# Bilinear interaction on eight cores: the order of the input reads, all w chunks ahead of the x tiles

## What was changed

The loop that issued w0, x0, w1, x1, x2, x3, w2 to w7 is replaced by two loops: w0 to w7, then x0 to x3. The same transfers go to the same buffers with the same semaphores; nothing else differs.

```diff
@@ -188,12 +188,10 @@
             def load_w(c):
                 sp.dma_start(w_raw[c % W_RAWS][:, :], w[c, :, :]).then_inc(raw_loaded[c % W_RAWS], 16)
 
-            for n in range(TILES):
-                if n < VECTOR_SPLITS:
-                    load_w(n)
-                load_x(n)
-            for c in range(VECTOR_SPLITS, W_RAWS):
+            for c in range(CHUNKS):
                 load_w(c)
+            for t in range(TILES):
+                load_x(t)
 
             for s in range(STEPS):
                 c, t = divmod(s, TILES)
```

## The computation

```python
# x: (2048, 32, 64) fp32, W: (496, 64, 64) fp32, one matrix for each pair of fields i < j
i_idx, j_idx = jnp.triu_indices(32, k=1)
proj = jnp.einsum('bpd,pde->bpe', x[:, i_idx, :], W)
y = proj * x[:, j_idx, :]          # (2048, 496, 64)
```

## The kernel as it stood

| | |
|---|---|
| time, median of 3 runs | 126.97 us (126.84 to 127.22) |
| profiled execution: its own time, its span on the slowest core | 127.4 us, 125.6 us |
| spans of the eight cores | 122.2 to 125.6 us |
| busy: PE, DVE, ACT, POOL | 88.6, 83.5, 84.7, 54.3 us |
| mean granted TensorE clock, core 2 | 0.928 |
| DMA queue 1 | 40.77 MB, 95.3% of 16 engines' span |
| read, written | 8.26 MB, 32.51 MB |
| w read, each of 8 | 496 KB, median 19.6 us from issue to landing |
| x read, each of 4 | 1024 KB, median 13.4 us |
| store, each of 32 | 992 KB, median 11.1 us |

### Its profile

The page is one execution under the profiler, slowest core; times in us unless marked ns, Lnnn a source line. Parts: engine busy times, 40 slices in busy tenths (PEclk is TensorE's granted clock), DMA queues, the critical chain, the costliest instruction groups (busy, mean ns, idle before and its releaser), DMA issues.

```text
span 125.6 us, 1576 instructions; the slowest of 8 cores (122.2 to 125.6 us)
## 1 busy us (share of the span) xinstructions
PE 88.6 (71%) x492; PEld 76.9 (61%) x492; DVE 83.5 (67%) x131; ACT 84.7 (67%) x160; POOL 54.3 (43%) x62
## 2 busy tenths in 40 slices
PE   0002669888999599969949995999499959991000
PEld 0001358667998499959948994899399948770000
DVE  0070585777999369969982899599539986995000
ACT  4334932859999779989996899799948995500000
POOL 2002032370279808882994478467926672000000
PEclk9999999999999769999995899999859999999755
DMA  2989999999999999999999999999999999999950
GB/s 40 317 260 314 329 329 302 349 360 430 387 331 339 344 351 346 351 336 354 331 354 336 354 349 351 354 339 354 349 351 354 346 341 351 346 344 356 351 210 23
DMA packets 6344, 40.86 MB, mean 325 GB/s; under 512 B 704, under 2 KB 704, under 8 KB 5824
## 3 DMA queue, kind: packets, MB, share of 16 engines
q1 hardware_dynamic: 6336, 40.77, 95.3%
HBM read 8.26 MB, written 32.51 MB: 325 GB/s over the span
## 4 chain that ended last, share of the span: by engine, by line
PE 54%; ACT 14%; issue 8%; DMA 6%; DVE 4%; POOL 3%; DVEq 0%; SPq 0%; POOLq 0%; ACTq 0%
PE slot L326 43%; PE turn_bank L310 12%; DMA x_sb<-x 6%; DVE stage L368 4%; ACT xT L270 3%; ACT w_sb L280 3%; ACT xT L269 3%; ACT xT L267 2%; POOL x_parts L221 2%; ACT x_parts L257 2%; POOL w_sb L231 1%; DVEq L107 0%; SPq L189 0%; POOLq L230 0%; ACTq L264 0%
## 5 line engine op out<-in xcount | busy, mean ns | idle before, releaser
L368 DVE TENSOR_TENSOR stage<-slot,x_sb 128x928 f32<-128x928 f32 (+16 forms) x124 | 78.0, 685 | 19.6 <-PE slot L326 18.3
L326 PE MATMUL slot<-w_sb,xT 128*128 128x512 f32 (+9 forms) x368 | 79.8, 364 | 12.4 <-issue 6.0
L326 PEld LDWEIGHTS slot<-w_sb,xT 128*128 128x128 f32 x368 | 61.8, 205 | 20.6 <-issue 8.5
L231 POOL TENSOR_TENSOR w_sb<-w_raw,w_sb 64x864 fp32r<-64x864 f32 (+23 forms) x24 | 30.0, 1248 | 21.9 <-issue 15.0
L221 POOL TENSOR_TENSOR x_parts<-x_sb,x_parts 128x256 f32<-128x256 f32 x32 | 23.7, 745 | 27.3 <-ACT x_parts L257 25.9
L310 PE MATMUL turn_bank<-ident,x_parts 128*128 128x128 f32 x124 | 21.3, 300 | 12.4 <-POOL x_parts L221 12.3
L267 ACT CAST xT<-turn_bank 128x512 fp32r<-128x512 f32 (+1 forms) x32 | 18.2, 569 | 16.9 <-PE turn_bank L310 16.9
L310 PEld LDWEIGHTS turn_bank<-ident,x_parts 128*128 128x128 f32 x124 | 16.0, 154 | 15.5 <-issue 10.6
L280 ACT CAST w_sb<-w_raw 64x992 fp32r<-64x992 f32 (+30 forms) x31 | 19.0, 618 | 3.7 <-DMA w_raw<-w 3.1
L269 ACT CAST xT<-turn_bank 64x512 fp32r<-64x512 f32 (+1 forms) x32 | 18.2, 570 | 0.4
L270 ACT CAST xT<-turn_bank 64x512 fp32r<-64x512 f32 (+1 forms) x32 | 18.1, 565 | 0.4
## 6 DMA issues: line engine op xcount, KB each, us to landing
out<-stage SPq DMA_DIRECT2D x32, 992.0 KB, 11.1
x_sb<-x SPq DMA_DIRECT2D x4, 1024.0 KB, 13.4
w_raw<-w SPq DMA_DIRECT2D x8, 496.0 KB, 19.6
```

The source lines that it names most:

```text
L231: nc.gpsimd.tensor_tensor(low, raw, high.bitcast(fp32), ALU.subtract).then_inc(w_lo_by_pool, 1)
L326: done = nc.tensor.matmul(slot[number % SLOTS][:, m * BANK + lo:m * BANK + hi], stacked[:, h, r:r + ROWS], w_sb[c % W_CHUNKS][:, a + lo:a ...
L368: done = nc.vector.tensor_tensor(stage[:, s % STAGES, a:b].rearrange("b (p e) -> b p e", e=E), slot[number % SLOTS][:, m * BANK:m * BANK + ...
```

## Measured

The edit cost 5.9% of the run time.

The kernel takes 134.43 us (median of 4 runs, 134.04 to 135.51) where the kernel before took 127.09 us on the same chip (126.84 to 127.43): a ratio of 1.0588, 95% interval 1.0535 to 1.0641, or 7.3 us slower. The forecast was 129.1 us, with a range up to 131.8.

What follows compares the result with a forecast made beforehand. The prediction took DMA traffic (40.8 MB) to bound the kernel; +1.0 to +2.0 us from the two bounds and some 0.5 us for gaps made about +2.2 us, so 129.1 us, range 127.4 to 131.8.

Steps and rivals of the forecast that it cites:

- the sign: For the whole kernel's time: slower, given a chance of 0.82, against 0.12 for the same and 0.06 for faster.
- the shape with two bounds: At the kernel's end: stores ending near 122.6 us plus small gaps, or compute giving 123.5; together +1.0 to +2.0 us.
- the size of the compute's lateness: From step 3 on: PE and VectorE run 5.5 to 6 us late, as later steps have no spare pace.
- Tile 0 was put at 20 us: Start of the kernel: x tile 0, landed at 9.1 us before, lands about 11 us later at about 320 GB/s.
- Steps 0 to 3 were expected to catch up: Early steps: first products near 24 us, w splits done by then, step 3 near 32.5 us where it was 26.9.
- bound by compute: At the kernel's end: VectorE's end at 114.1 + 5.8 = 119.9 us, plus issue and one store, gives 123.5.
- the bound by traffic: At the kernel's end: reads end near 28.5 us, 32 stores take 94 us, ending near 122.6; before, traffic ended near 121.5.
- 1.7 us for the lost overlap of reads and stores: Between 25 and 35 us: reads and stores together moved about 0.6 MB more than otherwise; losing this was called certain.
- 0.5 us for gaps at the starts of chunks: At chunk starts: PE waits, with the queued stores nearly used up, leave gaps costing some 0.5 us.

## Looking back

### Why the prediction was wrong

**The main cause of the 7.3 us.** The whole chain of compute hangs on x tile 0, and with all w chunks ahead of it ScalarE starts on that tile at 22.0 us instead of 9.15 on the slowest core (20.0 to 22.0 for 8.5 to 9.8 over the eight). Everything behind it, up to the last store's issue, moved by the same 12.8 us (114.7 to 127.5 us). In the kernel before, stores were queued at the end, 10.9 us from the last store's issue to the end of the span. After, that stretch is 6.1 us. The queue thus hid 4.8 us, and the rest was paid. With stores of half the size, which leave no such queue, the same change cost 11.9 us (120.63 to 132.53 us, one run each). With only four w chunks ahead, 5.7 us of lateness cost 0.5 us by the ratio of the medians (1.6 by the spans).

**Right: the sign, and the shape with two bounds.** The prediction said that the kernel before is bound by its traffic, that the compute runs several us ahead of it, and that the time is the later of the traffic's end and the compute's end plus one store. The orders of reads with whole stores (5.7 us late: +0.5 us; 12.8 us late: +7.3 us) and the half stores bear the shape out.

**Wrong, the main step: the size of the compute's lateness, 5.5 to 6 us forecast, 12.8 measured.** Two terms of it failed.

- Tile 0 was put at 20 us, from the bytes ahead of it at about 320 GB/s; on the slowest core it came at 22.0. That is 2 us of the error. The earliest of the eight cores had it at 20.0, but the slowest sets the time, and it had it latest.
- Steps 0 to 3 were expected to catch up. The prediction let step 3 start 12.5 us after tile 0 (at 32.5 us), as the splits of w chunk 1 would be done by then and only the landing of the last tile would hold it. It took 17.7 us (39.71 - 22.00), exactly as before (26.86 - 9.15). This is 5.2 us of the error. The splits of chunk 1 were not done. In this kernel they took 2.4 us on ScalarE from 25.73 us on. They stand behind tile 0's split and copies in ScalarE's program, so they wait for tile 0 although their data landed early. With the splits put ahead of tile 0, step 3 started 14.65 us after it, the last store was issued 3.4 us earlier, and the kernel took 131.89 us instead of 134.43. The 2.1 us left (14.65 against 12.5) is the loop from step to step. In that run steps 1, 2 and 3 started 4.2, 3.3 and 3.3 us behind the step before, with no wait for their tiles; the forecast had 8.5 us for the three (24 to 32.5). The loop runs through the split, GpSimd's subtraction, TensorE's transposes and ScalarE's copies, and the forecast had no term for it.

A misread row goes with this. The forecast put the first products of the kernel before at 17.7 us and let the splits of w hold them. They started at 12.91 us, right behind the copies of tile 0; what starts at 17.66 is TensorE's next ten products, behind the transposes of step 1:

```profile
12.91 2.02 PE L326 MATMUL slot<-w_sb,xT 128*128 128x512 f32 x4 [1.54 <-ACT xT L270]
...
16.76 0.90 PE L310 MATMUL turn_bank<-ident,x_parts 128*128 128x128 f32 x3 [1.82 <-POOL x_parts L221]
```

The prediction's bound by compute was VectorE's end, 114.1 us, plus the lateness, plus 3.6 us for issue and one store, set against the traffic's end at 121.5. With 12.8 us in place of 5.8 it gives 130.5, or +9.0 us, where 7.3 were measured (8.0 by the spans). So the lateness accounts for the miss, and the bound itself is 1 to 2 us too high; why is not taken apart here.

**Slips in the sums, without weight in the outcome.** 32 stores of 2.9 us are 93 us and not 94, so the bound by traffic would have moved by nothing instead of 1.1 us. Three more tiles of 1.05 MB at 320 GB/s behind tile 0 at 20 us land at 30 and not at 28.5; in the trace the reads ended near 30, and ScalarE waited for none of these tiles.

**Not borne out: 1.7 us for the lost overlap of reads and stores.** It was called certain, from slices of 360 to 430 GB/s in which both ran. It belongs to the bound by traffic, and after the change that bound is not the one that holds: a slice near 32 us moves 0 GB/s, and later ones dip to 121 and 188. Whether the overlap has a price of its own where traffic does bind was not tried. The 0.5 us for gaps at the starts of chunks did not appear either: from the start of step 3 to VectorE's last piece it is 85.3 us before and after.

**How it could have been seen.** The chain of waits of before shows the copies of tile 0, then ScalarE's split of w, then the split of tile 1, one behind the other on one engine (start us, us, what):

```profile
9.15 0.41 ACT x_parts L257
...
12.39 0.47 ACT xT L270
12.88 0.96 ACT w_sb L280
13.88 1.11 ACT w_sb L280 x2
15.01 0.24 ACT w_sb L280
15.25 0.32 ACT x_parts L257
```

What stands behind a wait in program order moves with the wait, whatever its own data do. The waits of the kernel after name it in one row (engine, line, what it waited for: us in total, times, longest):

```profile
ACT x_parts L255 <- DMA x_sb<-x: 13.5, 1, 13.5
...
DVE w_sb L348 <- ACT w_sb L278: 24.3, 2, 16.9
```

One wait for tile 0 and none for tiles 1 to 3: they landed in time for a chain that was late by then. VectorE stands 16.9 us waiting for a split of w whose data had long landed: with the split written ahead of tile 0, ScalarE began it at 8.16 us.

### What to carry to other kernels

The first load that the compute chain needs is worth its place at the head of the queue. Where the chain has no spare pace, as here, the lateness of that load moves all of it one for one, and what hid some of it was the queue of stores at the end (here 4 to 5 us). Read that queue off the time from the last store's issue to the end. Before counting on a catch-up, list what stands behind the late wait in each engine's program; work with its data at hand still waits if it is written behind it. A run with smaller stores shows about how much of a kernel's time is such a queue.

### What the runs showed of the hardware

A transfer queued behind others did not land when the bytes ahead of it had moved. In the kernel after, 4.06 MB of w and 1.05 MB of tile 0 make 5.1 MB, but by 22.0 us the slices add up to 6.1 MB (1,616 GB/s summed over six slices of 3.34 us, 5.4 MB, and 2.0 us at 360 GB/s, 0.7 MB). So about 1 MB of the tiles behind had moved before tile 0 was usable. In the kernel before it was 1.9 MB moved for 1.56 needed at 9.15 us. The Trainium skill, in "DMA: Bandwidth & Descriptors", section "Two DMAs through the same engine are not ordered", says that nothing at all orders DMAs across the 16 engines; the megabyte ahead agrees with that, though the runs don't show which engine was last. An estimate of landing from bytes alone was 2 us early here.
